# The 3x3 convolutions of two layers as three fp16 products, with shifted rows written by transfers inside SBUF

**Profile.** One profiled execution on the slowest core, in us unless ns is written; L12 is line 12 of the kernel. 1 busy time (PEld: TensorE's weight loads), 2 busy tenths in 40 slices (PEclk: granted clock), 3 DMA queues, 4 the chain that ended last, 5 costly groups with the idle time before them and its releaser, 6 DMA issues. The chain is left out here.

```text
span 11315.4 us, 128383 instructions
## 1 busy us (share of the span) xinstructions
PE 9733.2 (86%) x41051; PEld 3702.5 (33%) x41052; DVE 8621.2 (76%) x9340; ACT 7437.7 (66%) x5134; POOL 3534.7 (31%) x1156
## 2 busy tenths in 40 slices
PE   0499998999969999999999999995899995666665
PEld 0133332333324444444444444441233332222222
DVE  9777775555557888888888888885555559999999
ACT  0477776787837777777777777772678774454544
POOL 0377771000012222222222222220000007777777
PEclk9999999999989999999999999997999998888888
DMA  9566665666623666666666666667666658777776
GB/s 376 219 227 231 226 231 198 228 230 229 224 65 104 209 210 211 211 210 209 208 208 208 208 209 210 210 210 237 223 228 230 229 211 287 272 273 272 273 275 227
DMA packets 776454, 2532.40 MB, mean 224 GB/s; under 512 B 62048, under 2 KB 464608, under 8 KB 595808
## 3 DMA queue, kind: packets, MB, share of 16 engines
q1 hardware_dynamic: 776416, 2531.95, 65.1%
HBM read 1583.79 MB, written 947.91 MB: 224 GB/s over the span
## 5 line engine op out<-in xcount | busy, mean ns | idle before, releaser
L506 PE MATMUL l_ps<-l_pad,l_wt 128*64 128x512 f32 x18432 | 3962.5, 593 | 73.1 <-POOL l_pad L407 37.8
L468 ACT ACTIVATE l_pad<-l_raw,bias,scale 32x2048 f32<-32x2048 f32 (+2 forms) x1024 | 2115.5, 2090 | 586.6 <-PE l_ps L506 280.0
L1035 PE MATMUL ft_psb<-ft_col_m,ft_zh 128*128 128x512 f16 x8192 | 2436.7, 379 | 0.0
L506 PEld LDWEIGHTS l_ps<-l_pad,l_wt 128*64 128x64 f32 x18432 | 1306.3, 136 | 2727.3 <-issue 2727.3
L781 PE MATMUL sp_ps<-sp_h,sp_woff 128*128 128x512 f32 x2048 | 1203.2, 742 | 778.3 <-DVE sp_res L834 772.4
L1093 POOL CAST ft_xh<-ft_raw 128x2048 f16<-128x2048 f32 x128 | 241.9, 1890 | 4913.3 <-DVE ft_raw L1190 4913.3
L1035 PE MATMUL ft_psb<-ft_col_m,ft_zl 128*128 128x512 f16 x4096 | 1552.6, 379 | 0.0
L594 DVE SCALAR_TENSOR_TENSOR l_res<-l_ps,cols,l_raw 128x512 f32<-128x512 f32 x1024 | 755.8, 748 | 879.4 <-PE l_ps L506 861.3
L1024 PE MATMUL ft_psa<-ft_row_m,ft_xh 128*128 128x512 f16 x4096 | 1223.5, 380 | 81.9 <-POOL ft_xl L1095 42.5
L712 POOL TENSOR_TENSOR sp_dy<-sp_x 128x2048 f32<-128x2048 f32 x128 | 580.6, 4536 | 2091.6 <-DMA sp_x<-x_dram 1663.2
L1184 DVE SCALAR_TENSOR_TENSOR ft_zl<-ft_psa,ft_zh 128x1024 f16<-128x1024 f32 x512 | 624.1, 1219 | 703.3 <-ACT ft_zh L1105 703.3
(11 more groups left out here) (216 smaller groups left out, 12579.6 us busy)
## 6 DMA issues: line engine op xcount, KB each, us to landing
l_raw<-x_dram SPq DMA_DIRECT2D x256, 1280.0 KB, 7.2
x_dram<-l_res SPq DMA_DIRECT2D x256, 1024.0 KB, 4.7
ft_pair<-both_dram SPq DMA_DIRECT2D x256, 1024.0 KB, 7.8
l_raw<-in_xr SPq DMA_DIRECT2D x128, 1280.0 KB, 7.2
xs_raw<-in_xr SPq DMA_DIRECT2D x128, 1024.0 KB, 4.8
ft_raw<-x_dram SPq DMA_DIRECT2D x512, 256.0 KB, 8.4
both_dram<-ft_mg SPq DMA_DIRECT2D x512, 256.0 KB, 7.1
both_dram<-ft_an SPq DMA_DIRECT2D x512, 256.0 KB, 3.4
```

The lines of the kernel that those rows point to most:

```text
L468: return nc.scalar.activation(pad[h][first:last, half, :, 1:W + 1], raw[k][first:last, off:off + GS, :], ACT.Identity, bias=keep["bias"][f ...
L506: ins = nc.tensor.matmul(ps[half * HALF:(half + 1) * HALF, h, j, :], wt[:, half, kx, :], window(pad[h], half, j, kx), start=(kx == 0), sto ...
L1035: ins = nc.tensor.matmul(ps_b[:, i % 2, pc, :], z[i][:, wc, im * W + pc * P:im * W + (pc + 1) * P], col_m[:, half, wc, 1 - im:3 - im, :].r ...
```

**Old kernel.**

| | before |
|---|---|
| time, median of 3 | 11314.47 us (11311.35 to 11314.54) |
| the profiled execution's own time | 11317.22 us |
| span of the profiled execution | 11315.4 us |
| TensorE matmul (PE) busy | 9733.2 us, 86% |
| VectorE (DVE) busy | 8621.2 us, 76% |
| ScalarE (ACT) busy | 7437.7 us, 66% |
| GpSimd (POOL) busy | 3534.7 us, 31% |
| the second layer's convolution | from about 1800 us to about 3130 us of the span |

**Reference program.**

```python
# layer 1 (the second)
x = x + conv3x3(_gn(x), W, padding=1) + b
# layer 2 (the third): a 2D fractional Fourier transform, its magnitude and angle mixed by w
x = x + einsum('oc,bchw->bohw', w, concat([abs(Y), angle(Y) / PI], axis=1))
# layer 3 (the fourth), first part
out = einsum('oi,bihw->bohw', proj_w, _gn(x)) + proj_b
h = depthwise_conv3x3(out, dw_w, padding=1) + dw_b
# then batch norm of h, gelu, offsets by off_w, tanh, and a bilinear sampling of _gn(x)
x = x + grid_sample(_gn(x), ref + offset)
```

**Patch.** The second and the fourth layer go through a new function, `conv16_phase`. Inputs and weights are each split into a high and a low fp16 part, and three products are summed (high x high, low weight x high input, high weight x low input). ScalarE writes the normalised strip twice: rounded to fp16 (`up_hi`) and in float32 (`exact`); GpSimd subtracts to make the low part (`up_lo`). VectorE copies both parts to the second form (`down`), and SyncE overwrites 64 of its partitions with rows shifted by one group, in two transfers from SBUF to SBUF. VectorE and SyncE do this for strip n + 2 ahead of their work on strip n. The second layer's bias is added in the third layer's mixing step, and the fourth layer's table `inner` shrinks to 4 groups of rows.

```diff
--- before.py
+++ after.py
-        group_scalars(nc, B, keep, 0, dram["x1"])
-        conv_phase(nc, B, t, keep, "l1", dram["x1"], dram["x2"], (t["w1"],), COL_B1)
-        group_scalars(nc, B, keep, 1, None)
+        group_scalars(nc, B, keep, 0, dram["x1"], None)
+        conv16_phase(nc, B, t, keep, "l1", dram["x1"], dram["x2"], (t["w1"],), None)
+        group_scalars(nc, B, keep, 1, None, COL_B1)
         fourier_phase(nc, B, t, keep, dram["x2"], dram["both"], dram["x3"])
-        group_scalars(nc, B, keep, 2, dram["x3"])
-        conv_phase(nc, B, t, keep, "l3", dram["x3"], dram["h"], (t["w3_p"], t["w3_d"]), COL_DWB)
+        group_scalars(nc, B, keep, 2, dram["x3"], None)
+        conv16_phase(nc, B, t, keep, "l3", dram["x3"], dram["h"], (t["w3_p"], t["w3_d"]), COL_DWB)
...
+def conv16_phase(nc, B, t, keep, tag, src, dst, weights, bias_col):
...
+    PW = W + 2
+    HALF = P // 2
+    LB = 4
+    BODIES = B * STRIPS // LB
...
+        raw = [sb(f"raw{k}", [P, GS + 2, W]) for k in range(LB)]
+        exact = [sb(f"exact{k}", [P, GS + 1, W]) for k in range(2)]
+        up = [sb(f"up{k}", [P, 2, (GS + 1) * PW], FP16) for k in range(LB)]
+        down = [sb(f"down{k}", [P, 2, GS * PW], FP16) for k in range(LB)]
+        up_hi, up_lo = [x[:, 0, :] for x in up], [x[:, 1, :] for x in up]
+        down_hi, down_lo = [x[:, 0, :] for x in down], [x[:, 1, :] for x in down]
+        res = [sb(f"res{k}", [P, GS * W]) for k in range(2)]
...
+            def load(b, g0, k):
+                sp.dma_start(raw[k][:, :, :], src[bass.ds(b, 1), :, bass.ds(g0, GS + 2), :]
+                             .rearrange("a p g w -> (a p) g w")).then_inc(loaded[k], 16)
+            def store(b, g0, k):
+                sp.dma_start(dst[bass.ds(b, 1), :, bass.ds(g0, GS), :].rearrange("a p g w -> (a p) (g w)"),
+                             res[k][:, :]).then_inc(stored[k], 16)
+            def shift(n, k):
+                sp.wait_ge(whole_done, n + (N0 + 1))
+                for first in (0, 3 * C):
+                    sp.dma_start(down[k][first:first + C, :, :], up[k][first:first + C, :, PW:(GS + 1) * PW]) \
+                        .then_inc(shifted[k], 16)
+            for k in range(LB):
+                load(0, k * GS, k)
+            shift(0, 0)
+            shift(1, 1)
+            per = STRIPS // LB
+            with sp.Fori(0, BODIES - 1) as m:
+                b, g0 = sp.snap(m // per), sp.snap(m % per * (LB * GS))
+                next_b, next_g0 = sp.snap((m + 1) // per), sp.snap((m + 1) % per * (LB * GS))
+                for k in range(LB):
+                    shift(m * LB + (k + 2), (k + 2) % LB)
+                    sp.wait_ge(res_ready[k % 2], (2 * m + (2 * M0 + k // 2 + 1)) * NT + 1)
+                    store(b, g0 + k * GS, k % 2)
+                    load(next_b, next_g0 + k * GS, k)
...
+        def inside(tile):
+            return tile.rearrange("p (g w) -> p g w", w=PW)[:, :, 1:W + 1]
+        @block.scalar
+        def _(act):
+            act.wait_ge(w_ready, was_ready + 1)
+            with act.Fori(0, BODIES) as m:
+                b = act.snap(m // (STRIPS // LB))
+                for k in range(LB):
+                    n = m * LB + k
+                    act.wait_ge(loaded[k], (m + (M0 + 1)) * 16)
+                    act.wait_ge(strip_done, n + (N0 + 1))
+                    act.wait_ge(lo_done, n + (N0 + 1))
+                    act.sem_inc(act_passed, 1)
+                    for out in (inside(up_hi[k]), exact[k % 2][:, :, :]):
+                        for first, last, off in ((0, 3 * C, 1), (3 * C, P, 0)):
+                            ins = nc.scalar.activation(out[first:last, :, :], raw[k][first:last, off:off + GS + 1, :],
+                                                       ACT.Identity, bias=n_bias[first:last, bass.ds(b, 1)],
+                                                       scale=n_scale[first:last, bass.ds(b, 1)])
+                        ins.then_inc(up_done, 1)
+        @block.gpsimd
+        def _(pool):
+            with pool.Fori(0, BODIES) as m:
+                for k in range(LB):
+                    n = m * LB + k
+                    pool.wait_ge(up_done, n * 2 + (N0 * 2 + 2))
+                    pool.sem_inc(pool_passed, 1)
+                    nc.gpsimd.tensor_tensor(inside(up_lo[k]), exact[k % 2][:, :, :], inside(up_hi[k]),
+                                            ALU.subtract).then_inc(lo_done, 1)
...
+                    n, h, u = m * LB + k, k % 2, m * 2 + k // 2
+                    pe.wait_ge(shifted[k], (m + (M0 + 1)) * 32)
+                    pe.wait_ge(res_ready[h], u * NT + (M0 * 2 * NT + 1))
+                    for j in range(NT):
+                        for kx in range(3):
+                            for wts, tiles in ((w_hi, (up_hi, down_hi)), (w_lo, (up_hi, down_hi)), (w_hi, (up_lo, down_lo))):
+                                for half in range(2):
+                                    rows = tiles[half][k][:, 2 * j * PW:(2 * j + 2) * PW].rearrange("p (g w) -> p g w", w=PW)
+                                    ins = nc.tensor.matmul(ps[half * HALF:(half + 1) * HALF, h, j, :],
+                                                           wts[:, half, kx, :], rows[:, :, kx:kx + W],
+                                                           start=(kx == 0 and wts is w_hi and tiles[0] is up_hi),
+                                                           stop=(kx == 2 and tiles[0] is up_lo))
+                        ins.then_inc(tile_done[h], 1)
...
+                dve.sem_inc(strip_done, LB)
+                dve.sem_inc(lo_done, 2)
...
+            def below(n, k):
+                dve.wait_ge(up_done, n * 2 + (N0 * 2 + 1))
+                nc.vector.tensor_copy(down_hi[k], up_hi[k][:, 0:GS * PW])
+                dve.wait_ge(lo_done, n + (N0 + 3))
+                nc.vector.tensor_copy(down_lo[k], up_lo[k][:, 0:GS * PW]).then_inc(whole_done, 1)
+            def finish(n, u, k, m):
+                h = k % 2
+                dve.wait_ge(stored[h], (u + 2 * M0) * 16 + 1)
+                odd = m % (STRIPS // LB)
+                for j in range(NT):
+                    dve.wait_ge(tile_done[h], (u + 2 * M0) * NT + (j + 2))
+                    if j == NT - 1:
+                        dve.sem_inc(strip_done, 1)
+                    o = res[h][:, j * 512:(j + 1) * 512]
+                    if fused:
+                        at = odd if (k == 0 and j == 0) else odd + 1 if (k == LB - 1 and j == NT - 1) else 1
+                        add = inner[:, bass.ds(at, 2), :].rearrange("p g w -> p (g w)")
+                    else:
+                        add = raw[k][:, 1 + 2 * j:3 + 2 * j, :].rearrange("p g w -> p (g w)")
+                    nc.vector.scalar_tensor_tensor(o, ps[:, h, j, :], size[:, 4:5], add, ALU.mult, ALU.add) \
+                        .then_inc(res_ready[h], 1)
+                dve.wait_ge(res_ready[h], (u + (2 * M0 + 1)) * NT + 1)
+                for j in range(NT):
+                    ins = nc.vector.bn_stats(strip_stats[h][:, j, :], res[h][:, j * 512:(j + 1) * 512])
+                ins.then_inc(stat_w, 1)
+                dve.wait_ge(stat_w, n + (N0 + 1))
+                nc.vector.tensor_scalar(
+                    all_stats[:, bass.ds(n, 1), :].rearrange("p n v -> p (n v)"),
+                    strip_stats[h][:, :, :].rearrange("p n v -> p (n v)"), 1.0, None, ALU.mult).then_inc(stat_c, 1)
+            def body(m, last):
+                for k in range(LB):
+                    if not (last and k >= LB - 2):
+                        below(m * LB + (k + 2), (k + 2) % LB)
+                    finish(m * LB + k, m * 2 + k // 2, k, m)
+            below(0, 0)
+            below(1, 1)
+            with dve.Fori(0, BODIES - 1) as m:
+                body(m, False)
+            body(BODIES - 1, True)
...
             def mix_take(s, j):
                 dve.wait_ge(mixed[j], s + 1)
                 dve.wait_ge(mix_stored[j], s * 16 + 1)
-                nc.vector.tensor_tensor(res[j][:, :], whole(ps_a[:, j, :, :]), old[j][:, :], ALU.add) \
+                nc.vector.scalar_tensor_tensor(res[j][:, :], whole(ps_a[:, j, :, :]),
+                                               keep["cols"][:, COL_B1:COL_B1 + 1], old[j][:, :], ALU.add, ALU.add) \
                     .then_inc(mix_taken[j], 1)
...
-    ind = ind.reshape(P, G, W)
-    return dict(gavg=gavg, cavg=cavg, dft=dft, nsq=nsq, ident=np.eye(C, dtype=np.float32), ind=ind)
+    ind = ind.reshape(P, G, W)[:, (0, 1, 1, G - 1)]
+    return dict(gavg=gavg, cavg=cavg, dft=dft, nsq=nsq, ident=np.eye(C, dtype=np.float32), eye=np.eye(P, dtype=np.float32),
+                ind=np.ascontiguousarray(ind))
```

More of the change, by code:

```diff
@@ L94, in build @@
         keep["padded_turns"] = 0
+        keep["setup_sems"] = [ctx.enter_context(nc.semaphore("conv_" + name)) for name in
+                              ("w_in", "w_ready", "setup", "to_pe", "from_pe", "act_passed", "pool_passed")]
+        keep["setup_turns"] = (0, 0, 0, 0)
```

(158 more changed lines are left out.)

**Estimate beforehand.** The prediction took a two-strip dependence chain as the bound: 3.0 + 7.2 + 9.4 + 5.7 + 1.2 + 1 us make 27.5, 13.8 a strip. Adding 3.5 us on 256 strips, 890 us, it forecast 12200 us, between 11900 and 12550.

**After the run.** Change in run time: +5.8%.

The changed kernel takes 11969.88 us (11968.05 to 11975.19); the kernel before, timed beside it, 11314.51 us. The ratio is 1.0581, with a 95% interval of 1.0562 to 1.0599: the change costs 655 us. The span of the profiled execution is 11966.3 us.

The account below looks back on a forecast made before the run.

Parts of the forecast that it names:

- low copy: VectorE's copy of the low fp16 part in the two-strip chain, forecast at about 1.2 us.
- four result tiles: VectorE's finish of a strip, between low copy and load in the two-strip chain, forecast at 3.0 us.
- four ScalarE passes: ScalarE's passes of 2304 columns in the two-strip chain, after the load, forecast at 9.4 us.
- GpSimd's subtraction: Making the low part, after ScalarE in the two-strip chain: 5.1 to 6.7 us, taken as 5.7.
- One reason in the prediction: Both changed layers: the load of strip n + 4 waits for strip n's finish because it reuses that `raw` buffer.
- the fp16 matmuls, two halves side by side: TensorE in the changed layers: 72 matmuls at 0.219 us each, paired, 7.9 us a strip, beside the chain.
- the halves did not run side by side: Far-side case on TensorE: 72 x 0.219 us are 15.8 us a strip, time about 12720 us.
- The transfers lie beside the chain: SyncE's transfers inside SBUF were forecast to lie outside the two-strip chain, adding no term to its sum.
- The load: Load of strip n + 4 after strip n is finished, in the two-strip chain, forecast at 7.2 us.
- queue and semaphores: Overhead between the steps of the two-strip chain, guessed at about 1 us.
- the smaller table of the fourth layer and the longer setup and first fill: Side effects outside the steady strip loop, assumed to cancel, so given no net size.
- The way to a faster time: Changed layers: overlap leaves only ScalarE's 9.4 us a strip, saving 0.9 us on 256 strips, about 11080 us; faster 0.07.

**Why the prediction was right.**

**The main cause.** The two changed convolutions became slower, as the prediction said, because VectorE and SyncE prepare strip n + 2 before they finish strip n, while strip n + 4 is loaded into strip n's input buffer only once strip n is finished. That ties every second strip into one chain: low copy, four result tiles, load, four ScalarE passes, GpSimd's subtraction, low copy. In the changed kernel's trace it takes 25.73 us for two strips without a gap, 12.87 us a strip, where the float32 convolution took 10.3 us; on 256 strips that makes about 655 us, and the measured difference is 655 us. It was shown by turning the order in both engines, which adds no buffer and leaves nothing out: the time fell from 11969.88 to 11588.96 us, 381 of the 655. With VectorE's order turned alone it did not fall (12014.92 us), since SyncE still waited for the low copy before it issued the load.

One reason in the prediction holds in only one of the two layers. It has the load wait because it reuses the input buffer; but in the fourth layer VectorE adds the table `inner` and never reads that buffer, which is free once ScalarE has read it. There only the program order of SyncE, result first and load after, keeps the load back, and the pace is the same (312 ScalarE passes from 8700 to 9700 us, 311 from 2000 to 3000). An earlier load there was not tried.

**TensorE is off the path.** The prediction said that the fp16 matmuls, two halves side by side, need about 7.9 us a strip and lie beside the chain; if the halves did not run side by side, they would need 15.8 us. They do: at the full clock the trace has pairs of matmuls starting every 0.21 to 0.22 us, so the 36 pairs of a strip need about 7.7 us.

```profile
2104.43 0.38 PE L787 MATMUL l_ps<-l_up,l_w_hi 128*64 128x512 f16 x1
2104.43 0.38 PE L787 MATMUL l_ps<-l_down,l_w_hi 128*64 128x512 f16 x1
...
2104.64 0.38 PE L787 MATMUL l_ps<-l_up,l_w_lo 128*64 128x512 f16 x1
2104.64 0.38 PE L787 MATMUL l_ps<-l_down,l_w_lo 128*64 128x512 f16 x1
```

With one product computed instead of three the kernel took 11964.62 us, 5 us less. TensorE's mean granted clock is 0.86 from 2000 to 3000 us: after it had idled 6.66 us its pairs began every 0.42 us, at a granted clock of 0.50 (the lower level, 1.2 GHz, from 2099.9 to 2103.3 us), and later every 0.21 to 0.22 us at 1.00 (the upper level, 2.4 GHz, from 2104 to 2109 us). In the changed kernel none of this reaches the time.

**The transfers lie beside the chain.** The prediction put them there too. The page of the changed kernel names them as what TensorE waited for, 1009.6 us in all. With both transfers inside SBUF left out the kernel took 11965.91 us, 4 us less. A releaser tells which wait ended last, not what the wait is worth: TensorE had slack, and waited for VectorE's result tiles instead.

**ScalarE is on the chain** although it idles 28% of the time in the second layer. With its second pass over each strip (the float32 copy) left out the kernel took 11625.24 us, 345 us less. VectorE's statistics are off the chain: taking them twice, 2.47 us more of VectorE's time a strip, made 12019.11 us, 49 us more instead of 632.

**The sizes.** The forecast was 27.5 us for two strips and 12200 us; measured are 25.73 and 11969.88. The term that was most too large is GpSimd's subtraction, taken as 5.7 us between two rows of other stages and measured as 4.49 on average. The upper of the two, the third layer's subtraction of 2048 columns, took 5.96 us on average but 4.05 at its fastest; 4.05 us scaled to the 2304 columns of a strip are 4.56, close to the measured value. So that row held a slowing of its own stage, whose cause no run tested. The low copy was put at 1.2 us by a float32 row and took 0.70, as fp16; four result tiles took 2.72 instead of 3.0, ScalarE 9.25 instead of 9.4. The load took 7.3 us, nearly as before (7.2), and about 1.2 us are left for queue and semaphores, which were guessed at 1. The prediction let the smaller table of the fourth layer and the longer setup and first fill cancel; they did, within about 10 us a layer: counted by ScalarE's passes a strip takes 12.86 us instead of 10.28, which on 128 strips is 330 us, and the second layer lost 332.5 us and the fourth 319.4. By the same count the 256 strips make 660 us, so that the sum above meets the 655 us to the microsecond is luck of rounding.

**The way to a faster time did not come.** In it the steps overlap so far that only ScalarE binds, put at 9.4 us a strip and measured as 9.25, and the kernel is faster than before. Even with both orders turned it does not get there: 11.3 us a strip, because the transfers then land after 6.5 us instead of 3.6, the loads after 9.3 instead of 7.3, and the way round four input buffers, with TensorE's matmuls in it, is the next limit. That the four-buffer loop binds there is read from its trace; it was not tried with more buffers.

**What to carry to other kernels.**

When a change moves work off the engine that was full, write down for each buffer the loop from its release to its next release, in the program order of every engine, and add up the durations: here that sum over two strips gave the time, and no engine's busy share did. Work "ahead" by k strips with n buffers leaves a loop over n - k strips (here 4 - 2) if the engine that frees the buffer must first do the work ahead. Turning the order of two calls in one engine does not open such a loop while another queue keeps the old order. And a releaser with a large total is only a candidate: take it away before believing it.

**What the runs showed of the hardware.**

- A load's landing time is no constant. At 1280 KB its median was 7.3 us in the changed kernel, 8.8 with VectorE's order turned, 8.8 with ScalarE's second pass left out, and 9.3 with both orders turned, where transfers, store and load followed more closely. The share of DMA time in use was 0.67, 0.66, 0.73 and 0.75 in these four, and with the transfers inside SBUF left out it was 0.50 and a load still took 7.3: the share alone does not tell the landing time. Gains on the other steps were partly given back there: about 2 us of the 4.65 taken from ScalarE.
- VectorE's move of 24 numbers a partition took 0.18 us by itself and 3.79 us when it began while GpSimd's two-input subtraction ran; it ended with GpSimd's instruction, at 2110.44 and 2110.40 us. In the other order, with ScalarE's second pass left out, GpSimd's subtraction took 4.82 us where a 0.70 us copy of VectorE's had begun 0.14 us ahead of it, beside 4.40 where none had. Four of VectorE's statistics took 2.47 us whether a subtraction ran beside them (with both orders turned, from 2117.30 us, inside a subtraction from 2115.96 to 2120.36) or not. The Trainium skill, page "SBUF — State Buffer", section "Who interferes with whom", says that a copy or a tensor_scalar in one of VectorE's two-port modes shares a port pair with GpSimd, and that the later one waits until the other is done. The trace agrees, with 3.79 us beside 0.18; that the move ran in such a mode is not shown by itself.
